# Expert regions at fixed places, 78 row tiles in place of 84, and dummy rows written one expert at a time by SyncE

**Profile.** The page is one execution under the profiler, slowest core; times in us unless marked ns, Lnnn a source line. Parts: engine busy times, 40 slices in busy tenths (PEclk is TensorE's granted clock), DMA queues, the critical chain, the costliest instruction groups (busy, mean ns, idle before and its releaser), DMA issues.

```text
span 745.3 us, 13130 instructions
## 1 busy us (share of the span) xinstructions
PE 652.6 (88%) x3651; PEld 499.4 (67%) x3651; DVE 449.3 (60%) x1882; ACT 326.1 (44%) x1037; POOL 368.3 (49%) x377
## 2 busy tenths in 40 slices
PE   7575799998999998966998779989998987899995
PEld 5445789885877767865998644566663875366763
DVE  5741356686899997633455420657754966367764
ACT  2121456746876643332554200645542732174551
POOL 0647346335311365455455655257662156546676
PEclk8586899999999999897999759999999976899998
DMA  9763467323303034744567052332595311354330
GB/s 287 267 198 100 126 180 222 105 74 123 112 0 72 12 92 125 197 134 123 167 199 216 30 166 67 99 120 74 149 241 163 120 44 50 94 169 118 111 92 14
DMA packets 87031, 94.19 MB, mean 126 GB/s; under 512 B 12156, under 2 KB 65439, under 8 KB 86704
## 3 DMA queue, kind: packets, MB, share of 16 engines
q1 hardware_dynamic: 74400, 74.46, 35.0%
q0 software_dynamic: 10880, 15.07, 6.1%
q10 hardware_dynamic: 1680, 3.82, 1.5%
HBM read 64.42 MB, written 33.76 MB: 132 GB/s over the span
## 4 chain that ended last, share of the span: by engine, by line
PE 52%; issue 16%; DVE 13%; POOL 5%; another core or an unknown queue 5%; ACT 5%; DMA 3%; SPq 1%; ACTq 1%; DVEq 0%; POOLq 0%
PE ps L900 9%; PE ps L827 9%; PE ps L907 8%; PE ps L835 7%; PE ps L932 4%; ACT ht L1513 3%; PE ps L849 2%; PE ps L882 2%; POOL y L1624 2%; PE ps L890 2%; PE ps L914 2%; PE ps L745 2%; PE ps L784 2%; PE ps L875 1%
## 5 line engine op out<-in xcount | busy, mean ns | idle before, releaser
L1620 POOL DMA_INDIRECT xs<-X,IDX x128 | 126.4, 987 | 115.8 <-issue 65.0
L1513 ACT ACTIVATE ht<-ps,CL 128x128 f32<-128x128 f32 x336 | 94.5, 374 | 129.6 <-PE ps L827 80.3
L1624 POOL DMA_INDIRECT y<-yt,xi x84 | 83.3, 992 | 99.5 <-DVE yt L1253 87.4
L835 PE MATMUL ps<-W,ht 128*128 (+1 forms) x672 | 95.0, 292 | 23.4 <-ACT ht L1513 12.8
L835 PEld LDWEIGHTS ps<-W,ht 128*128 128x128 f32 x672 | 86.8, 204 | 29.3 <-issue 28.8
L827 PE MATMUL ps<-xt,w1s 128*128 128x128 f32 x672 | 95.5, 295 | 5.2 <-DVE xt L1247 4.0
L827 PEld LDWEIGHTS ps<-xt,w1s 128*128 128x128 f32 x672 | 88.7, 209 | 7.9 <-DVE xt L1247 5.6
L1611 POOL TENSOR_TENSOR sma<-sma,MH 128x4 f32<-128x4 f32 (+1 forms) x24 | 30.6, 1280 | 68.4 <-DVE sma L962 62.8
L932 PE MATMUL ps<-MT,KC 128*128 128x512 f32 x118 | 59.4, 659 | 3.9 <-DVE qb L1204 2.0
L1253 DVE SCALAR_TENSOR_TENSOR yt<-ps,xb 128x128 f32<-128x128 f32 x84 | 24.0, 287 | 64.3 <-PE ps L835 40.2
L1570 ACT ACTIVATE hb<-ps 128x320 f32<-128x320 f32 x64 | 27.1, 430 | 59.7 <-PE ps L900 44.6
(11 more groups left out here) (214 smaller groups left out, 1333.4 us busy)
## 6 DMA issues: line engine op xcount, KB each, us to landing
w1s<-in_w SPq DMA_DIRECT2D x84, 256.0 KB
W<-in_w1x SPq DMA_DIRECT2D x17, 512.0 KB
wx<-in_w1x SPq DMA_DIRECT2D x15, 512.0 KB
X<-y SPq DMA_DIRECT2D x24, 256.0 KB
xs<-ZX SPq DMA_DIRECT2D x32, 185.0 KB
xi<-xs SPq DMA_DIRECT2D x84, 66.0 KB
x<-xs SPq DMA_DIRECT2D x22, 148.0 KB
xs<-ZB SPq DMA_DIRECT2D x2, 1320.0 KB, 8.6
```

The source lines that it names most:

```text
L835: r = e.matmul(ps[TILE_BANKS[i % len(TILE_BANKS)]][:, 0:P], HT[i % NHT][:, c, :], W02[:, bass.ds(r0 * F + c * P, P)], start=(c == 0), stop ...
L1513: r = e.activation(HT[i % NHT][:, c, :], ps[TILE_BANKS[i % len(TILE_BANKS)]][:, c * P:(c + 1) * P], ACT.Gelu, bias=CL[:, bass.ds(r0 * 4 + ...
L1620: return e.indirect_dma_start(dst, bass.IndirectOffsetOnAxis(ap=IDX[:, n:n + 1], axis=0), X[:, n, 0:w], None, bounds_check=hi, oob_is_err= ...
L1624: return e.indirect_dma_start(dst, bass.IndirectOffsetOnAxis(ap=ix, axis=0), src, None, bounds_check=hi_home, oob_is_err=False, engine_sem ...
```

**Timings so far.**

| | before |
|---|---|
| median of 3 runs, us | 749.74 (749.26 to 752.57) |
| the profiled execution's own time, us | 746.65 |
| its span, us | 745.3 |
| mean granted TensorE clock | 0.912 |
| PE busy, us and share | 652.6, 88% |
| VectorE (DVE) busy | 449.3, 60% |
| GpSimd (POOL) busy | 368.3, 49% |
| ScalarE (ACT) busy | 326.1, 44% |
| PE in the chain that ended last | 52% |
| HBM read, written | 64.42 MB, 33.76 MB |

**Reference program.**

```python
x = x + 0.5 * _L0_ffn_ref(_layernorm(x), wr, br, w1, b1, w2, b2)      # pass 0
x = x + _L0_attn_ref(_layernorm(x), ...)
x = x + 0.5 * _L0_ffn_ref(_layernorm(x), wr, br, w1, b1, w2, b2)      # pass 1
...
def _L0_ffn_ref(x, ...):                       # E = 8 experts, 128 -> 512 -> 128
    expert_id = argmax(x @ wr + br)
    h = gelu(einsum('bsh,ehf->ebsf', x, w1) + b1)
    y = einsum('ebsf,efh->ebsh', h, w2) + b2
    return einsum('ebsh,bse->bsh', y, one_hot(expert_id, E))
```

**Modification.** Each expert gets a fixed region of 33 tiles in the DRAM buffer, so a row's place is the expert's base plus its rank. The counts run on from batch to batch of chunks, and a batch can be sent once its own ranks are known. The groups of pass 0 become 3, 2 and 3 chunks; a group opens only tiles that are full, and the last one has the rest: 5, 8 and 26 tiles in each pass, 39 + 39 = 78. The writes of dummy rows over all places are gone; instead SyncE writes 128 dummy rows behind the last row of each expert (`pad`, 8 in a pass), and the last group's loads wait for them. The tables of all engines are written anew.

```diff
-SPLIT = ((3, 5), (3, 2, 3))
+SPLIT = ((3, 2, 3), (3, 2, 3))
...
-MORE = 2
-EXTRA = [GNT[g] + MORE - 1 if IS_LAST[g] else 0 for g in range(NG)]
-ROOM = [E0 + EXTRA[g] if IS_LAST[g] else GNT[g] + (0 if IS_FIRST[g] else MORE) for g in range(NG)]
...
+RT = NT + 1
+DUMMY = E0 * RT
+SEEN = [(g[-1] + 1) * CT for g in GROUPS]
+ROOM = []
+for g in range(NG):
+    done = 0 if IS_FIRST[g] else SEEN[g - 1] - (E0 - 1)
+    ROOM.append(SEEN[g] + (E0 - 1 if IS_LAST[g] else 1 - E0) - done)
...
+OLD = 2 * (E0 - 1)
...
-BATCH = [range(0, 3), range(3, 6), range(6, 8), range(8, 11), range(11, 13), range(13, 15), range(15, 16)]
+BATCH = [range(0, 1), range(1, 3), range(3, 5), range(5, 8), range(8, 11), range(11, 13), range(13, 15), range(15, 16)]
...
             last = next(k for k in range(g, NG) if IS_LAST[k])
-            end = TILE0[g + 1] if g == last else TILE0[last] + E0
+            end = TILE0[g + 1] if g == last else TILE0[last] + OLD
...
             SP.wait_ge(sem("zero"), 2)
-            fill0(e, 0)
-            for c in range(TURNED + 3, NC):
-                load_x(c)
+            for p in range(2):
+                e.dma_start(xs0[p][DUMMY * P:(DUMMY + 1) * P, :], ZX[:, 0:ROW]).then_inc(sem(f"fill{p}"), 16)
...
+                    if IS_LAST[g]:
+                        SP.wait_ge(sem(f"fill{GP[g]}"), 16 * (E0 + 1))
+                    SP.wait_ge(sem("rgrp"), RG_PLACE[g])
...
+                elif stage == "pad":
+                    p, k = divmod(i, E0)
+                    SP.wait_ge(sem("rgrp"), RGRP[GP.index(p) + len(SPLIT[p]) - 1] + 1)
+                    SP.wait_ge(sem("zero"), 2)
+                    r0 = nc.values_load(FA[p][0:1, k:k + 1], engines=(e.engine,), min_val=0, max_val=(DUMMY - 1) * P,
...
+                    e.dma_start(xs0[p][bass.ds(r0, P), :], ZX[:, 0:ROW]).then_inc(sem(f"fill{p}"), 16)
...
                 elif stage == "rsel":
...
+                    e.tensor_tensor(at, b[:, 0:n].rearrange("p (e n) -> p e n", n=nt), hots(OH, i), ALU.mult).then_inc(s, 1)
                     DVE.wait_ge(s, k + 1)
...
                     e.tensor_reduce(IDX[:, t0:t0 + nt], rt_u[:, 0:n].rearrange("p (e n) -> p n e", n=nt), AX.X, ALU.max).then_inc(s, 1)
...
-                    if i == 0:
-                        ACTE.wait_ge(sem("rsel"), 5)
-                        for g in range(1, GP.index(1)):
-                            fill0(e, g)
...
-                        POOL.wait_ge(sem("rsel"), 5 * (g + 1))
-                        if p:
-                            POOL.wait_ge(sem(fill_name(g)), sum(filled0(k) for k in range(GP.index(1), NG)))
-                        else:
-                            for k in range(g + 1):
-                                POOL.wait_ge(sem(fill_name(k)), filled0(k))
-                        send(xs0[p], hi_tile[p], n, ROW).then_inc(sem(f"sent{g - GP.index(p)}"), 16)
+                        POOL.wait_ge(sem("rsel"), RSEL[BOF[p * NC + c]] + 2)
+                        send(xs0[p], hi_tile, n, ROW).then_inc(sem(f"sent{g - GP.index(p)}"), 16)
```

More of the change, by code:

```diff
@@ L84 @@
 NBS = sum(b[0] < NC for b in BATCH)
+GB = [BOF[GP[g] * NC + GROUPS[g][-1]] for g in range(NG)]
+RSEL = np.cumsum([0] + [3 if b in GB else 2 for b in range(NB0)]).tolist()
 NHS, NYE = 5, 3
[L88 to L97, removed]
+FILL_AFTER = [("aout", n) for n in (3, 3, 4, 4)] + [("edown", n) for n in (2, 4, 6, 8)]
+RG_NAMES = ("old", "rows", "a", "tiles", "end", "begin", "step", "top", "low", "base")
+RG_COUNT = [(10, 5, 8) if IS_LAST[g] else (5, 3, 9) for g in range(NG)]
+RGRP = np.cumsum([0] + [sum(c) for c in RG_COUNT]).tolist()
+RG_FULL = [RGRP[g] + RG_COUNT[g][0] for g in range(NG)]
+RG_TABLE = [RG_FULL[g] + RG_COUNT[g][1] for g in range(NG)]
+RG_PLACE = [RG_TABLE[g] + (8 if IS_LAST[g] else 6) for g in range(NG)]
 WARM = [
@@ L165 @@
 HEAT = [
[L166 to L178, removed]
+    ("zero", 1),
+    ("zero", 1),
+    ("oh", 10),
+    ("oh", 10),
+    ("oh", 10),
+    ("rgrp", 17),
+    ("rgrp", 17),
+    ("rgrp", 17),
 ]
@@ L346, in ring_of @@
         return "recur"
-    if stage == "pscore" and (i < NC or i != BATCH[BOF[i]][0]):
+    if stage == "pscore" and (BOF[i] < len(TILE_BANKS) or i != BATCH[BOF[i]][0]):
         return None
@@ L447, in build @@
         AV = sb("AV", [P, 1])
-        ZB = sb("ZB", [P, ZR, ROW])
         ZX = sb("ZX", [P, ROWX])
@@ L514, in build @@
         RS = W1[NEN:NEN + 2]
-        xs0 = [dram(f"xs0_{p}", PLACES[p] * P, ROW) for p in range(2)]
+        xs0 = [dram(f"xs0_{p}", (DUMMY + 1) * P, ROW) for p in range(2)]
         xs1 = [dram(f"xs1_{m}", E1 * REACH, ROWX) for m in range(2)]
@@ L533, in bank @@
         def bank(stage, i):
-            return ps[TILE_BANKS[BOF[i]] if stage == "pscore" and i < NC else PLACE[stage, i][0]]
+            return ps[TILE_BANKS[BOF[i]] if stage == "pscore" and BOF[i] < len(TILE_BANKS) else PLACE[stage, i][0]]
         def moments(k):
@@ L615, in home_again, with wait_table @@
             return sem(f"home{k}"), 16 * len(range(k, TILE0[NG], NHS)) + 48 * (q // NYE + 1)
-        def wait_table(lane, g, i):
-            if not IS_LAST[g] or i >= E0:
-                lane.wait_ge(sem("rte"), 3 * (g + 1))
+        def wait_table(lane, g):
+            lane.wait_ge(sem("rgrp"), RG_TABLE[g])
         def wait_scattered(lane, g):
@@ L682, in sp_program @@
                         wait_scattered(SP, j)
-                    if IS_LAST[g] and k >= E0:
-                        a = (PLACE0[g] + k - E0) * P
-                        src = xs0[GP[g]][a:a + P, :]
-                    else:
-                        SP.wait_ge(sem("rslot"), SLOTS[g])
-                        r0 = nc.values_load(SL[g][0:1, k:k + 1], engines=(e.engine,), min_val=0, max_val=PLACES[GP[g]] - 1,
-                                            skip_runtime_bounds_check_because="a place among a pass's tiles, held to its range")
-                        src = xs0[GP[g]][bass.ds(r0 * P, P), :]
+                    if IS_LAST[g]:
+                        SP.wait_ge(sem(f"fill{GP[g]}"), 16 * (E0 + 1))
+                    SP.wait_ge(sem("rgrp"), RG_PLACE[g])
+                    r0 = nc.values_load(SL[g][0:1, k:k + 1], engines=(e.engine,), min_val=0, max_val=DUMMY,
+                                        skip_runtime_bounds_check_because="a tile of an expert's rows, or the one behind them by its min")
+                    src = xs0[GP[g]][bass.ds(r0 * P, P), :]
                     if i >= NXS:
@@ L696, in sp_program @@
                     e.dma_start(XI[i % NXI][:, :], src).then_inc(sem(f"xi{i % NXS}"), 16)
+                elif stage == "pad":
+                    p, k = divmod(i, E0)
+                    SP.wait_ge(sem("rgrp"), RGRP[GP.index(p) + len(SPLIT[p]) - 1] + 1)
+                    SP.wait_ge(sem("zero"), 2)
+                    r0 = nc.values_load(FA[p][0:1, k:k + 1], engines=(e.engine,), min_val=0, max_val=(DUMMY - 1) * P,
+                                        skip_runtime_bounds_check_because="a row of an expert's tiles, held to its range")
+                    e.dma_start(xs0[p][bass.ds(r0, P), :], ZX[:, 0:ROW]).then_inc(sem(f"fill{p}"), 16)
                 elif stage == "tw":
                     g = group_of(i)
-                    wait_table(SP, g, i - TILE0[g])
+                    wait_table(SP, g)
                     r0 = expert_of(e, g, i - TILE0[g])
@@ L781, in pe_program @@
                         PE.wait_ge(sem("aout"), BATCH[BOF[i]][-1] % NC + 1)
-                    b = (take("pscore", i) if i == k0 >= NC else bank("pscore", k0))[:, (i - k0) * CT * en:(i - k0 + 1) * CT * en]
+                    b = (take("pscore", i) if i == k0 and BOF[i] >= len(TILE_BANKS) else bank("pscore", k0))[:, (i - k0) * CT * en:(i - k0 + 1) * CT * en]
                     for j in range(CT):
@@ new lines, in dve_program, with whole @@
+                    if i in GB:
+                        DVE.wait_ge(sem("ck"), 32)
+                        e.tensor_tensor(CN[GB.index(i)][:, :], b[:, 256:256 + E0], by_expert(1), ALU.add).then_inc(s, 1)
+                elif stage == "rfull":
+                    s, k, n = sem("rgrp"), RGRP[i], LOTS[i]
+                    ne = 2 * E0 if IS_LAST[i] else E0
+                    def whole(out, rows, n, first, op, k):
+                        tk = rt_k[:, 0:E0 * n].rearrange("p (e n) -> p e n", n=n)
+                        e.tensor_tensor(tk, rows.unsqueeze(2).broadcast_to([P, E0, n]),
+                                        KC[:, K_K + first:K_K + first + n].unsqueeze(1).broadcast_to([P, E0, n]), op).then_inc(s, 1)
+                        DVE.wait_ge(s, k + 1)
+                        e.tensor_reduce(out, tk, AX.X, ALU.add).then_inc(s, 1)
+                        DVE.wait_ge(s, k + 2)
+                    DVE.wait_ge(sem("rsel"), RSEL[GB[i] + 1])
+                    DVE.wait_ge(s, k)
+                    if not IS_LAST[i]:
```

(64 more changed lines are left out.)

542 lines of the change are left out of this document (209 added, 333 removed).

**Outcome.** Change in run time: +1.0%.

The kernel with the change takes 761.31 us (median), against 752.57 us for the kernel before in the same batch of runs. The ratio is 1.0102, with a 95% interval of 1.0081 to 1.0123: it is 1.0% slower. The forecast was 731 us.

What follows compares the result with a forecast made beforehand. GpSimd's 32 scatters were taken to bound pass 0's opening, TensorE the tiles after it. Gains of 13 + 4.5 + 3 - 2 = 18.5 us gave 731 us, 8 times in 10 between 714 and 743.

Steps and rivals of the forecast that it cites:

- four terms: Whole kernel: 13 us from the opening, 4.5 from pass 0's tiles, 3 from pass 1, less 2 for attention overlap; 18.5 us.
- The opening: Start of pass 0: first scatter near 14 us, 7 us hole gone, scatters end near 57 us, 13 us earlier.
- the whole rest of pass 0: Pass 0 behind its last scatter: all of it moves up by the 13 us won at the start.
- Two tiles fewer in pass 0 and a later attention: Pass 0: two tiles fewer save 4.5 us; attention starting after 14 last-group tiles, not 8, costs 2 us.
- The tile's price: Both passes: a tile costs PE 2.27 us in its two layers.
- The overlap term: End of pass 0: attention starts later and overlaps less with tiles; 2 us taken off the gain.
- Pass 1: Four tiles fewer (9 us), 5 more behind an earlier last scatter, only 13 run ahead, not 22; 3 us net gain.
- The prediction's sentence for the other side: Later attention and pass 1, with 26 tiles behind its last scatter, not 21, lose the opening's gain; about 754 us.

**Why the prediction of 731 us was wrong.**

The prediction summed four terms to 18.5 us of gain; the changed kernel took 761.31 us, a ratio of 1.0102, where 731 had been forecast. In the profiled executions, 745.3 and 755.1 us long, the terms came out as follows.

**The opening: 13 us forecast, none measured. This is the step that failed first.** The prediction said that the first scatter would start at 14 us, the hole of 7 us would disappear, the last scatter would come near 57 us and "the whole rest of pass 0" would move up by 13. The first scatter came at 14.13 us. The last came at 69.76, where it had been (69.61): a hole of 9.35 us opened ahead of the 21st scatter, and the last four scatters stood behind two results, the first of which came another 3.90 us late. The prediction counted scatters and their idle time of 0.30 us, and took it that VectorE and TensorE run on beside them. They do not. In the changed kernel 16 scatters stand in one string while the scores of chunks 5 to 7 are made; VectorE took them at 42.9 us, though TensorE had them at 35.3, and with the zeros behind the scores left out and the opening reordered, where they were ready at 31.9 us, it took them at 42.9 us too.

Its second half failed as well: the rest of the pass does not move with the last scatter. When that scatter was moved to 61.85 us by order alone, the 9th result still left at 89.4 us and the kernel was no faster (763.57 us), for VectorE stood still until 2.0 us after a string of 12. With five pauses of 2.6 us put into the strings of that kernel, the scores were taken at 32.19 us, the hole was gone, the 9th result left at 84.1 us and the attention ended 4.2 us earlier, 6.4 earlier than in the changed kernel. So it is shown that strings of scatters made other engines' signals late and held the opening up. What the pauses brought back is a third to a half of the 13 us; they did not remove every string, and where the rest went is open.

Long strings are not new with the change. The kernel before has one of 15, of row and result scatters, that ends at 73.14 us, and VectorE waits through most of it:

```profile
75.70 0.49 DVE L1253 SCALAR_TENSOR_TENSOR yt<-ps,xb 128x128 f32<-128x128 f32 x2 [11.26 <-remote]
```

What the change did was to put the longest string of the opening ahead of the scores on which the later scatters wait. The forecast took the old waits for work that could be pulled together.

**Two tiles fewer in pass 0 and a later attention: 4.5 less 2 us forecast, about 1 measured at the attention's end.** The tile's price was right (2.25 us against 2.27). The overlap term was too small. The 25th result of pass 0 left 1.3 us earlier than before (126.18 against 127.52); with 4.5 us for two tiles, the attention should have ended 5.8 us earlier, but it ended 1.2 us earlier (296.9 against 298.0), so 4.6 us were lost where 2 were forecast. Its first chunk may be loaded only after 27 results instead of 20, and its statistics began at 136.9 instead of 120.7 us. In other profiles with the same order of the pass the attention ended up to 2 us earlier still, so this size is rough. The kernel before with that gate, its order shifted and not rewritten, took 768.64 us against 752.07, which overstates what such a gate costs in an order written for it.

**Pass 1: 3 us of gain forecast, 3.7 us of loss measured** from the attention's end to the last result scatter (129.3 us against 125.6). In five more profiles with the new order of the pass it took 133.6 to 138.0 us, in two more with the old order 128.4 and 129.0, so the loss is rather 6 us, and about as large as that of any other part. The four tiles that went were mostly of those that TensorE runs while it waits for the last group anyway: 32 results stood behind the last row scatter before, 37 after. Five of its tiles were finished by 333 us, ten before, so the start of the pass is the weak place, with a string of 14 scatters there (9 at most before) and a wait of 14.0 us on VectorE at its end. When results were put among the scatters, that wait fell to 4.8 us but the last group came 10 us later, and the kernel stayed at 761.28 us. A tile taken away at the end of the pass does pay: without the last three the kernel took 750.23 us. How the loss divides between the string and the tiles' places was not measured.

**Everything behind: nothing forecast, 7.3 us of loss measured.** The prediction gave no time to the tables that were written anew for the recurrent block. That block's stretch went from 77.2 to 83.0 us. With the old order put back there and nothing else, the stretch was 77.1 us and the kernel took 755.57 us, ratio 1.0035 [0.9995, 1.0075]. Some 5 of the measured 8.7 us are shown to be this. Why the new order is slower is open: whether its strings of 8 scatters do it there, too, was not tried. The first mixture of 16 took 2.9 us more (107.3 against 104.4). Its first transpose came 13.3 us behind the last row scatter instead of 9.7, as TensorE still had matmuls on zeros to work off, begun 5.1 us later than before; that is more than the whole 2.9 us. What made them start late is open. Its rewritten order was not tried cleanly: the old kernel with the new order on four engines took 103.8 us there, but kept the old order of SyncE.

**The main cause, outright.** The two layers' work of six tiles, 13.5 us of TensorE by the prediction's price, was saved, and waits took the gain back at nearly every place. The expected 13 us of the opening were not made, since its scatters were bunched in a string of 16 that held the scores up until 42.9 us; and a rewritten order in an untouched block cost 5 us, which is two thirds of the measured loss (1.0102 falls to 1.0035 without it). The prediction's sentence for the other side (attention later, five more tiles behind pass 1's last scatter, 754 us) named the overlap and pass 1, which both did lose, but let the opening win its 13 us and did not name the blocks behind.

The Trainium skill, page "Trainium Architecture — The Big Picture", section "What this means for kernel authors", says: "A matmul on TensorE doesn't block a copy on VectorE unless you put a semaphore between them." The traces agree, and show what hangs on the second half: the matmuls and copies of the opening have one between them, and it was seen 10.9 us late.

**What to carry to other kernels.**

When a queue's first and last transfers start says little if its instructions slow down the handshakes of everyone else: look for waits without a releaser and see whether they end just after a burst of indirect transfers, before counting on a denser burst. Price a removed piece of work at the place in the static order where it stood: taking away tiles ahead of a gate for which the engine waits anyway brought no gain here, and behind it 2.6 us each. Count padding work too: a run of matmuls on zeros that starts late holds up the real work behind it. And when a change comes with a rewritten order, stages that its idea does not touch need a term in the sum as well; compare their lengths event by event.

**What the runs showed of the hardware.**

- Signals between engines arrive late while GpSimd issues many indirect scatters back to back (0.97 us each, 0.30 apart). Waits without a releaser ended 1.4 us after a string of 6, 1.5 after 8, 2.0 after 12, 2.3 after 14 and 2.7 after 16; in the kernel before they ended 1.0 after 4 and 2.6 after 15. The latest signal came 10.9 us after the matmul that sent it. With 4 in a string and 2.6 us of other GpSimd work between, the same signal came within 0.04 us of the matmul's modelled end. But strings of 4 are not free of it (a wait of 4.44 us behind one in the kernel before), and some signals come through inside long strings: one wait of 12.23 us ended 2.5 us before the end of a string of 15. What holds them is not shown.
- The Trainium skill, page "SBUF — State Buffer", section "A bandwidth-pool intuition that's wrong (but worth ruling out)", has a transfer from GpSimd's queue at about 620 ns alone and about 3,100 ns beside a VectorE copy. No such stretching is seen here: the 128 row scatters of after take 0.99 us on average (126.2 us in all) and 1.25 us at most, with VectorE running or waiting beside them. It is the other engines that stand still.
